# The rotary swap of each query: one swap for both queries, or one for each

**Profiler page.** One profiled execution on the slowest core, in us unless ns is written; L12 is line 12 of the kernel. 1 busy time (PEld: TensorE's weight loads), 2 busy tenths in 40 slices (PEclk: granted clock), 3 DMA queues, 4 the chain that ended last, 5 costly groups with the idle time before them and its releaser, 6 DMA issues.

```text
span 1441.3 us, 27381 instructions
## 1 busy us (share of the span) xinstructions
PE 1358.0 (94%) x9920; PEld 1183.8 (82%) x9920; DVE 1154.1 (80%) x2591; ACT 1184.9 (82%) x2347; POOL 999.4 (69%) x577
## 2 busy tenths in 40 slices
PE   6979999999999999999999999999999999999988
PEld 4768888887888878887888888888788888888877
DVE  5958888876788878777788789877678878887788
ACT  4659888898788888988788888889878888888886
POOL 6886677776776766668766677777676676666750
PEclk9989999999999999999999999999999999999999
DMA  9742222212333322211344222222234212221110
GB/s 268 225 122 57 61 54 63 63 49 63 80 101 78 81 60 63 60 30 52 78 99 101 60 61 63 63 56 56 62 75 107 78 49 63 63 63 42 37 30 30
DMA packets 46954, 106.80 MB, mean 74 GB/s; under 512 B 9333, under 2 KB 17830, under 8 KB 46822
## 3 DMA queue, kind: packets, MB, share of 16 engines
q1 hardware_dynamic: 43360, 94.01, 25.9%
q0 software_dynamic: 3296, 11.01, 2.7%
q10 hardware_dynamic: 166, 0.03, 0.0%
HBM read 48.92 MB, written 9.96 MB: 41 GB/s over the span
## 4 chain that ended last, share of the span: by engine, by line
PE 51%; POOL 21%; ACT 14%; DMA 5%; DVE 4%; SPq 3%; issue 2%; POOLq 0%; DVEq 0%; ACTq 0%
POOL q_x L403 9%; PE turn L1615 7%; PE ring L1560 7%; PE ring L1590 6%; PE u_ps L1634 6%; PE ring L1591 5%; PE ring L1592 5%; POOL swapped L403 5%; DMA swapped<-q_x 4%; POOL q_y L403 4%; ACT k_hi L801 4%; SPq L432 3%; PE u_ps L1651 3%; PE o_ps L1679 3%; ACT q_y L737 2%; PE o_ps L1680 2%
## 5 line engine op out<-in xcount | busy, mean ns | idle before, releaser
L1108 DVE TENSOR_SCALAR_CACHE_REDUCE probs<-ring,c_t 128x1024 f32<-128x1024 f32 (+7 forms) x512 | 414.8, 810 | 59.5 <-PE ring L1592 50.9
L1119 DVE SCALAR_TENSOR_TENSOR probs_s<-turn,probs_hi 128x512 f16<-128x512 f32 (+1 forms) x640 | 390.9, 631 | 77.2 <-ACT probs_hi L832 72.8
L823 ACT ACTIVATE probs<-probs,row_min 128x1024 f32<-128x1024 f32 (+7 forms) x512 | 394.2, 773 | 34.0 <-DVE probs L1108 30.3
L832 ACT ACTIVATE probs_hi<-turn 128x512 fp32r<-128x512 f32 (+1 forms) x640 | 338.0, 550 | 82.0 <-PE turn L1615 66.4
L1615 PE MATMUL turn<-ident,probs_r 128*128 128x128 f32 x2304 | 273.3, 243 | 46.2 <-DVE probs_s L1119 44.0
L1590 PE MATMUL ring<-k_hi,q_hi 128*128 128x512 f32 (+3 forms) x768 | 306.4, 399 | 0.0
L1156 DVE SCALAR_TENSOR_TENSOR acc<-o_ps,row_inv,acc 128x256 f32<-128x256 f32 x474 | 227.6, 480 | 98.1 <-PE o_ps L1680 92.1
L1615 PEld LDWEIGHTS turn<-ident,probs_r 128*128 128x128 f32 x2304 | 241.3, 141 | 74.7 <-DVE probs_s L1119 50.0
L1591 PE MATMUL ring<-k_lo,q_hi 128*128 128x512 f32 (+3 forms) x768 | 270.8, 353 | 0.0
L1592 PE MATMUL ring<-k_hi,q_lo 128*128 128x512 f32 (+3 forms) x768 | 270.2, 352 | 0.0
L1634 PE MATMUL u_ps<-probs_hi,kv_nat 128*128 128x256 f32 x1143 | 225.5, 300 | 1.2 <-ACT probs_hi L832 0.9
(11 more groups left out here) (245 smaller groups left out, 2458.1 us busy)
## 6 DMA issues: line engine op xcount, KB each, us to landing
swapped<-k_rope SPq DMA_DIRECT2D x128, 128.0 KB, 2.3
wv<-wv_scratch SPq DMA_DIRECT2D x62, 256.0 KB, 4.2
wp<-wp_scratch SPq DMA_DIRECT2D x62, 192.0 KB, 3.5
wp<-wp_scratch SPq DMA_DIRECT2D x31, 256.0 KB, 3.1
swapped<-q_y SPq DMA_DIRECT2D x62, 128.0 KB, 2.3
swapped<-q_x SPq DMA_DIRECT2D x62, 128.0 KB, 2.3
k_hi<-qb_kv_hi SPq DMA_DIRECT2D x16, 256.0 KB, 3.7
k_lo<-qb_kv_lo SPq DMA_DIRECT2D x16, 256.0 KB, 4.7
```

The source lines that it names most:

```text
L823: act.activation(p, p, ACT.Exp, scale=-1.0, bias=row_min[:, r:r + 1], accum_out=row_sum[:, g % 4, w, h:h + 1]).then_inc(exp_ready, 1)
L832: act.activation(probs_hi[:, r % TURNED, 0:width], turn[r % 2][:, 0:width], ACT.Identity, scale=RAISE).then_inc(turned_hi, 1)
L1108: dve.tensor_scalar(probs_of(g, w, h), ring[slot_of(entry)][:, KEY_COLUMN[qt]:KEY_COLUMN[qt] + keys], c_t[b % 2][:, qt, ds(pair * 2 + h, 1 ...
L1119: dve.scalar_tensor_tensor(out=probs_low(g, w, first_kt, tiles), in0=turn[r % 2][:, 0:width], scalar=RAISE, in1=probs_hi[:, r % TURNED, 0: ...
```

**Starting point.**

| what | value |
|---|---|
| median of 3 runs | 1443.02 us (1441.72 to 1446.44) |
| the profiled execution: its time, its span | 1443.45 us, 1441.3 us |
| mean granted TensorE clock | 0.974 |
| busy, PE / DVE / ACT / POOL | 94% / 80% / 82% / 69% |
| the chain that ended last, PE / POOL / ACT / DMA | 51% / 21% / 14% / 5% |

**Reference program.**

```python
def _apply_rope(t):
    ...
    t1, t2 = (t[..., :R // 2], t[..., R // 2:])
    return jnp.concatenate([t1 * cos - t2 * sin, t2 * cos + t1 * sin], axis=-1)
...
q = jnp.concatenate([queries_c, queries_r], axis=-1)
k = jnp.concatenate([keys_c, keys_r], axis=-1)
scores = jnp.einsum('bhqd,bhkd->bhqk', q, k) * scale
scores = jnp.where(causal[None, None], jnp.float32(-1000000000.0), scores)
probs = jax.nn.softmax(scores, axis=-1)
...
x = x + attention(xn) + xn @ binarized(weight).T + bias
```

**Change tried.** The semaphore `swap_done`, which counted all swaps, is replaced by three: one for the keys, one for each query. SyncE issues the two transfers of q_x as soon as ACT has written q_x and the rotation of the keys has left `swapped`; it then waits for q_y and issues its two. POOL's operation 3 (q_x times cosine) waits for the swap of q_x, operation 4 (q_y times cosine) for that of q_y.

```diff
--- before.py
+++ after.py
@@ -281,7 +281,8 @@
         keys_spread = [sem(f"keys_spread{s}") for s in range(2)]
         wp_loaded, wv_loaded = sem("wp_loaded"), sem("wv_loaded")
         evacuated = sem("evacuated")
-        swap_done, rope_step, hi_step, k_lo_ready = sem("swap_done"), sem("rope_step"), sem("hi_step"), sem("k_lo_ready")
+        keys_swapped, x_swapped, y_swapped = sem("keys_swapped"), sem("x_swapped"), sem("y_swapped")
+        rope_step, hi_step, k_lo_ready = sem("rope_step"), sem("hi_step"), sem("k_lo_ready")
         min_ready = sem("min_ready")
         exp_ready = sem("exp_ready")
         turn_full, turned_hi, turned_ready = sem("turn_full"), sem("turned_hi"), sem("turned_ready")
@@ -361,10 +362,6 @@
 
             return columns.rearrange("p (h n) -> p h n", h=2)
 
-        def swaps_done(m, which):
-
-            return 16 * SWAP_DMAS * (2 * m + which)
-
         def rope(engine, m, steps):
 
 
@@ -378,9 +375,9 @@
 
                     if m == 0:
                         engine.wait_ge(trig_loaded, 32)
-                    engine.wait_ge(swap_done, swaps_done(m, 0) if m > 0 else 16 * SWAP_DMAS)
-                if n == 3 and m > 0:
-                    engine.wait_ge(swap_done, swaps_done(m, 1))
+                    engine.wait_ge(keys_swapped, 16 * SWAP_DMAS * (m + 1))
+                if n in (3, 4) and m > 0:
+                    engine.wait_ge((x_swapped, y_swapped)[n - 3], 16 * 2 * m)
                 if n in (3, 4) and m == 0:
                     engine.wait_ge(first_swap[n - 3], 32)
                 if m > 0 and n in (3, 9):
@@ -416,6 +413,11 @@
 
         @block.sync
         def _(sp):
+            def swap_rows(rows, source, signal):
+
+                for a, b in ((rows, rows + 32), (rows + 32, rows)):
+                    sp.dma_start(swapped[a:a + 32, :], source[b:b + 32, :]).then_inc(signal, 16)
+
             def swap(m, which):
 
                 if which == 0:
@@ -424,12 +426,15 @@
 
                         sp.wait_ge(rope_step, (m - 1) * ROPE_OPS + 8)
                 else:
-                    sp.wait_ge(evacuated, m * PROJ_ITEMS + PROJ_ITEMS)
+                    sp.wait_ge(evacuated, m * PROJ_ITEMS + QUERY_X + 1)
 
                     sp.wait_ge(rope_step, m * ROPE_OPS + 3)
-                for rows, source in ((0, k_rope if which == 0 else q_y), (64, k_rope if which == 0 else q_x)):
-                    for a, b in ((rows, rows + 32), (rows + 32, rows)):
-                        sp.dma_start(swapped[a:a + 32, :], source[b:b + 32, :]).then_inc(swap_done, 16)
+                    swap_rows(64, q_x, x_swapped)
+                    sp.wait_ge(evacuated, m * PROJ_ITEMS + QUERY_Y + 1)
+                    swap_rows(0, q_y, y_swapped)
+                    return
+                swap_rows(0, k_rope, keys_swapped)
+                swap_rows(64, k_rope, keys_swapped)
 
             def load_wp(m):
 
```

**Estimate beforehand.** The prediction took POOL's rotary chain, started late by q_x's swap, to bound the stretch through ACT's fixed order. Nearly all of PE's 44.0 us of waits would go, about 3 kept back: 1443 - 41 = 1402 us, range 1394 to 1416.

**Effect.** Run time went down by 5.2%.

| | before | after |
|---|---|---|
| median, us | 1442.72 (1441.72 to 1446.44) | 1367.95 (1365.89 to 1368.46) |
| ratio to before | | 0.9475, 95% interval 0.9455 to 0.9494 |
| span of the profiled execution, us | 1441.3 | 1363.7 |
| mean granted TensorE clock | 0.974 | 0.997 |

The change saves 74.8 us in the medians, 77.6 us between the two profiled spans. That is almost twice the 41 us that were forecast. First the head of the page after: busy time, share of the span and count of each engine, and the chain that ended last.

A forecast was written before the change was run, and what follows sets the result against it.

The forecast's parts named there:

- the 41 us that were forecast: Whole kernel: forecast saving, from PE's 44.0 us of waits for probs_s with about 3 us kept for returning stalls.
- the chain from q_x's late swap: Per pair of heads: late q_x holds ACT 2.24 us at q_hi, delaying probs_hi and probs_s; PE waits 1.89 us.
- 1.5 us ahead of ACT's need: At ACT's q_hi: q_x ready near 791.8, as POOL's first product starts 4.0 us earlier, the second 3.7.
- ACT's 60.1 us and PE's 44.0 us: ACT's waits for q_x (27) and PE's for probs_s (26); nearly all should go, the gain exceeding the longest, 3.6.
- The 3 us set aside for stalls that return elsewhere: Whole kernel: about 3 us of the gain kept back for stalls that reappear elsewhere.
- slowed by POOL's earlier operations: Rival at PE's transposes: DVE, ACT without slack, DVE slowed by POOL; about 1444 us; chance within 0.3% was 0.04.
- the sum, 1443 - 41 = 1402: Whole kernel: nearly all of PE's 44.0 us of waits gone, about 3 us kept back, no work added; 1402 us.

**Why the prediction was right in direction and wrong in size.**

**Main cause.** The change lets q_x reach ACT before ACT asks for it, so PE's pauses of about 1.8 us, one in most steps, vanish; and with them goes the half clock (a granted clock of 0.50, 1.2 GHz) that followed most of them. Of the 77.6 us between the profiled spans, 42.8 are the pauses' own length, 29.2 are PE's shorter busy time, about 23 of them by the clock, and 5.2 are a wait at the start of the kernel. With POOL held back by 3.7 us behind the early swap the time returned to 1448.8 us, next to 1445.0 for the kernel before.

**The mechanism held.** The prediction followed the chain from q_x's late swap through POOL to ACT's q_hi, DVE's probs_s and PE, and put q_x 1.5 us ahead of ACT's need. In the same place after the change it is ready 1.4 us ahead; POOL begins its first query product 0.17 us behind k_lo instead of idling 4.08 us, and the second product waits 0.29 us for its own swap. One step had stood for all: in six others, where POOL has more to do, the lead is under 0.3 us, which was still enough.

**The waits went as forecast.** Nearly all of ACT's 60.1 us and PE's 44.0 us were to go: 0.7 and 1.2 us are left. The 3 us set aside for stalls that return elsewhere did not come, and DVE, which might have been slowed by POOL's earlier operations, was busy for 1150.3 us in place of 1154.1.

**The step that failed is the sum, 1443 - 41 = 1402.** It counted the pauses at their own length and left PE's work at its former speed: what the granted clock does behind a pause was put at nothing, without a reason. In the trace before, 17 of the 21 pauses of 1.79 us or more have a stretch at a granted clock of 0.50 beside them, mostly 3.4 us long and 61 us in all. Two neighbouring steps of that trace, both behind a pause of 1.8 us, took 41.22 us with such a stretch and 40.07 without. The missing term is worth about 23 us. It was to be seen ahead: a mean clock of 0.974 withholds 37.5 us of full speed in a span of 1441.3 us, and windows around a few of the pauses show where. The range, drawn about the same sum, went down to 1394 us only. The Trainium skill, page "TensorE: Matmul & The Clock Gate", section "HAM oscillation — how this bites in real kernels", tells of a kernel whose TensorE waits once in each pass of a loop and starts the next at half clock, and prices that as the throttled time times (1 - 1.2/2.4). By that page's price, 76 us at half clock before and 8 after make an estimate of (76 - 8) / 2 = 34 us. The traces agree that the half clock comes with most of the pauses and costs time, but less of it: PE's busy time fell by 29.2 us in all, and the clock's part of the time was about 23.

**The clock's share was shown by itself.** With the late swap left in and PE's pauses filled with idle products, the half clock beside the pauses went (76 us in all became 13) and the kernel took 1422.4 us in place of 1445.0. So about 23 us of the gain come from the clock even while q_x stays late. PE's busy time fell by 29, some 6 us more. Part of the difference goes with the pauses at full clock: in a step with a pause and no low stretch PE was busy for 38.09 us, and for 37.82 in the same step after the change. The rest stays open.

**The wait at the start** is not put down to the change. It took 6.3 us of PE before and 1.1 after, but 6.3 again with the early swap and one joint wait, and 3.9 with the late swap and filled pauses. Where it was 6.3, POOL had ended its preparation of the weights, which comes ahead of any swap of a query, at 78.4 to 78.8 us; in the other three profiles, with and without the early swap, at 74.6 to 75.2. Why POOL took longer there was not tried.

**What to carry to other kernels.**

Where PE sets the pace, price a recurring pause of PE twice: its length, and what the granted clock does in the microseconds behind it, from windows around some of the pauses, from neighbouring steps with and without a low stretch, and from the page's mean clock. When one group of transfers serves two consumers, issue and signal each part as soon as its own source and buffer are free: here an engine off the bottleneck, in most steps 1.4 us ahead of need instead of 2.2 behind it, was worth 5% of the kernel. A fix that only shortens such a pause can already win back the clock.

**What the runs showed of the hardware.**

Pauses of PE of 0.65 to 0.82 us, 21 in a run with the early swap and one joint wait, left the clock at 1.00; pauses of about 1.8 us were followed by 0.50 mostly but not always: 17 of 21 in the kernel before had it, and four alike in length (1.92, 1.82, 1.82 and 2.61 us) did not. With POOL held back behind the early swap, 8 of 15 pauses of 1.8 to 2.1 us did not have it either. Products that contribute nothing, 28 in each pause, held the clock and made the kernel faster by 1.6%. A stretch of 3.4 us at half clock cost a step about 1.2 us.
